# Graph-convolution stages of a four-stage fp32 network: biases added by a matmul, values split straight from PSUM, self weights from one masked multiply-sum

## The chip, the cores and the metric

The kernel runs on one core of one Trainium2 chip, as one launch. The metric is the device time of the launch in microseconds; lower is better. A core has five instruction streams that matter here: TensorE (PE in the rows; PEld is its weight load), VectorE (DVE), ScalarE (ACT), GpSimd (POOL) and SyncE (SP), which issues the DMAs. Each works through its own instructions in order; semaphores order them against each other.

## The reference

Four graph and attention layers follow each other on x (64 x 128 x 384, fp32) with an adjacency matrix per batch item; after each comes a residual and a layer norm. The change concerns the second and the fourth, which are the same computation with two layers and with one:

```python
def layer(h, params):
    u = jnp.einsum('bid,bjd->bij', h, h) / temper
    a = jax.nn.softmax(u, axis=-1)
    delta = a * adjacency_matrix
    attn = delta / (jnp.sum(delta, axis=-1, keepdims=True) + 1e-10)
    hl = h @ wl.T + b_l
    hs = h @ ws.T + b_s
    hr = h @ wr.T + b_r
    diag_a = jnp.diagonal(attn, axis1=1, axis2=2)
    ctx = (jnp.einsum('bij,bjd->bid', attn * upper, hl) + diag_a[..., None] * hs
           + jnp.einsum('bij,bjd->bid', attn * lower, hr))
    ...
    o = (ctx - mean) / jnp.sqrt(var + LN_EPS) * g + beta
    return (jax.nn.relu(o), None)
...
x = _layernorm(x + _L1_gnn_ref(...), axis=-1)
```

The biases are not zero in the inputs.

## The kernel before

The program is four stages one behind the other: gat_phase (called the first stage), digcn_phase with two layers (the two-layer stage), mha_phase, and digcn_phase with one layer (the one-layer stage). Each is written by hand, engine by engine: every engine has a function half, which lists its steps for one visit, and halves runs it over all visits in a loop. A visit is one layer on a pair of batch items. 64 items are 16 iterations of two pairs, so a cycle (one iteration) has 2 visits per layer: the two-layer stage has 16 x 4 = 64 visits, k = 0, 1 for layer 0 of the two pairs and k = 2, 3 for layer 1; the one-layer stage has 16 x 2 = 32.

An fp32 product is made from parts in the type fp32r: a value v is split into hi (rounded) and lo = v - hi, and the products hi x hi, lo x hi and hi x lo are summed in PSUM (split_product, line 147; nine matmuls of 128x384 for a 384-deep product).

In digcn_phase a visit is, on TensorE: scores (six fp32 matmuls into us, from h_f), project for jobs 0 to 3 (upper and lower values of the two items), the transposes of the next visit's h (open_visit, into tp), jobs 4 and 5 (self values), and attend (attention times values, into cx). The jobs' results go to pj, a ring of three PSUM slots: job j may start when slot j % 3 has been emptied.

```python
if j in (1, 2):
    after(pe, self_taken, GB * (v - 1) + j)
else:
    after(pe, f32_taken, LO_JOBS * v + (j - RING + 1 if j else 0))
```

How a value gets from pj into attend: VectorE adds the bias and writes an fp32 copy v_f (take_f32, line 1139), ScalarE rounds it to v_hi (take_hi, line 996), VectorE subtracts to v_lo (take_lo, line 1144). The next visit's h goes a like way: ScalarE copies tp to h_f (line 982) and h_f to h_hi (line 991), VectorE makes h_lo (line 1118). The biases v_bias are loaded broadcast over the partitions.

The weight of an item on itself is dself = (diagonal of e_s) x (diagonal of the adjacency): VectorE takes each by a multiply-sum with the identity (diagonal, line 1130; adjacency_diagonal, line 1113, once per pair), then multiplies the two (line 1134). ScalarE scales the self values by it (line 1006) and the self bias (line 1002), GpSimd adds these (g_own, line 939).

GpSimd also makes two masks from the adjacency (lines 901 and 903), the masked exponentials g_au (line 918), the powers of the norms, and the scale and shift rows of a finished pair (g_t, lines 926 and 932). VectorE closes the visit before at the start of each visit (close_sums to shift: g_part, g_cn, g_stats, g_mv, g_vs, g_nm), and for a finished pair takes the residual g_y and the statistics of the output; g_yv adds 1e-5 to the variance (line 1204).

SP loads the constants at the start of each stage; the counter c_loaded tells when all have landed.

## Time and profile before

| | us |
|---|---|
| median of 3 runs | 3232.73 |
| lowest, highest run | 3231.74, 3233.54 |
| span of the profiled execution | 3235.8 |
| two-layer stage, about | 920 to 1925 |
| one-layer stage, about | 2655 to the end |

| engine | busy us in the profile | share of the span |
|---|---|---|
| TensorE matmul | 2945.2 | 91% |
| VectorE | 2753.8 | 85% |
| ScalarE | 1838.6 | 57% |
| GpSimd | 1312.6 | 41% |

Matmuls overlap in the pipeline, so their busy time is not a sum of their durations. Busy shares are means over stages with different limits; what a change in one stage is worth is read from that stage. Names in the rows carry the stage's letter: g_v_lo is v_lo of a graph stage (the first stage has one too, with its own lines), mh_ belongs to mha_phase. "L1144" is a line of the program before. In rows of one engine, "[0.96 <-ACT g_h_f L982]" is the time that the engine stood idle before the row and what ended it.

### The profile page before, as it was taken

Reading aid. Unit: us, or ns where it says so; the run is one execution under the profiler, and the core shown is the slowest. Engines: PE = TensorE matmul, PEld = TensorE weight load, DVE = VectorE, ACT = ScalarE, POOL = GpSimd, SP = SyncE. Lnnn points to the kernel's source line nnn. Section 1 sums busy time; section 2 is a strip of 40 time slices with the busy share of each in tenths; the row PEclk is TensorE's granted clock in tenths of the full one; section 3 lists DMA queues with packets and bytes.
Section 4 is the critical chain, followed back from the end, with each engine's and each line's share of the span. In section 5 each row is a group of like instructions: output and inputs, shape, how many; then the busy total and the mean of one; then the engine's idle time right before and its main releaser. Section 6 shows DMA issues by size and latency. Waiting matters only on the chain. (4 is left out here: it accounts for less than half of the span.)

```text
span 3235.8 us, 66893 instructions
## 1 busy us (share of the span) xinstructions
PE 2945.2 (91%) x21760; PEld 2838.8 (88%) x21760; DVE 2753.8 (85%) x6342; ACT 1838.6 (57%) x4723; POOL 1312.6 (41%) x1282
## 2 busy tenths in 40 slices
PE   8999999999979999999899968999999978988886
PEld 8999999999979899899899868888888868877885
...
DMA packets 124127, 136.98 MB, mean 42 GB/s; under 512 B 8098, under 2 KB 124066, under 8 KB 124068
## 3 DMA queue, kind: packets, MB, share of 16 engines
...
q8 instruction: 33, 0.54, 0.1%
...
## 5 line engine op out<-in xcount | busy, mean ns | idle before, releaser
L147 PE MATMUL g_pj<-g_w_hi,g_h_hi 128*128 128x384 f32 x2112 | 735.5, 348 | 16.9 <-DVE g_v_f L1139 14.2
L147 PE MATMUL g_pj<-g_w_hi,g_h_lo 128*128 128x384 f32 x2112 | 712.9, 338 | 0.0
L147 PE MATMUL g_pj<-g_w_lo,g_h_hi 128*128 128x384 f32 x2112 | 485.1, 338 | 0.0
L147 PEld LDWEIGHTS g_pj<-g_w_hi,g_h_hi 128*128 128x128 f32 x2112 | 397.6, 188 | 30.2 <-DVE g_v_f L1139 27.1
L147 PEld LDWEIGHTS g_pj<-g_w_hi,g_h_lo 128*128 128x128 f32 x2112 | 397.9, 188 | 0.0
L147 PEld LDWEIGHTS g_pj<-g_w_lo,g_h_hi 128*128 128x128 f32 x2112 | 379.6, 188 | 0.0
L1507 POOL TENSOR_TENSOR mh_a_s<-mh_e_s,mh_rd 128x512 f32<-128x512 f32 x192 | 194.5, 1040 | 422.9 <-DVE mh_rd L1657 422.9
L996 ACT ACTIVATE g_v_hi<-g_v_f 128x384 fp32r<-128x384 f32 x384 | 196.9, 522 | 271.4 <-DVE g_v_f L1139 270.9
L939 POOL TENSOR_TENSOR g_own<-g_vself,g_bself 128x384 f32<-128x384 f32 x192 | 244.2, 1275 | 260.6 <-ACT g_vself L1006 260.6
L1144 DVE TENSOR_TENSOR g_v_lo<-g_v_f,g_v_hi 128x384 fp32r<-128x384 f32 x384 | 325.7, 865 | 7.7 <-ACT g_v_hi L996 6.4
L1565 ACT ACTIVATE mh_e_s<-mh_a_s,mh_nb 128x128 f32<-128x128 f32 x768 | 297.4, 397 | 7.9 <-DVE mh_nb L1639 7.9
L147 PE MATMUL g_pj<-g_h_hi,g_w_hi 128*128 128x256 f32 x1152 | 289.7, 281 | 2.4 <-DVE g_h_hi L484 2.4
L147 PE MATMUL g_pj<-g_h_hi,g_w_lo 128*128 128x256 f32 x1152 | 289.4, 281 | 0.0
L147 PE MATMUL g_cx<-g_v_hi,g_a_hi 128*128 128x386 f32 x384 | 151.6, 395 | 131.1 <-DVE g_a_lo L1149 102.3
L418 ACT ACTIVATE g_g_hi<-g_pj 128x512 fp32r<-128x512 f32 x192 | 114.7, 598 | 214.6 <-PE g_pj L147 214.6
L908 POOL TENSOR_TENSOR g_rr<-g_vs,mhalf_c 128x2 f32<-128x2 f32 x96 | 67.3, 701 | 380.7 <-DVE g_vs L1177 380.7
L147 PEld LDWEIGHTS g_pj<-g_h_hi,g_w_hi 128*128 128x128 f32 x1152 | 217.4, 189 | 2.8 <-DVE g_h_hi L484 2.8
L351 POOL TENSOR_TENSOR g_sd<-g_vs,half_c 128x2 f32<-128x2 f32 x64 | 44.5, 695 | 429.8 <-DVE g_vs L515 429.8
L147 PEld LDWEIGHTS g_pj<-g_h_hi,g_w_lo 128*128 128x128 f32 x1152 | 217.7, 189 | 0.0
L147 PEld LDWEIGHTS g_cx<-g_v_hi,g_a_hi 128*128 128x128 f32 x384 | 81.5, 212 | 153.1 <-issue 149.0
L1139 DVE TENSOR_TENSOR g_v_f<-g_pj,g_v_bias 128x384 f32<-128x384 f32 x384 | 207.8, 549 | 4.7 <-DMA g_b_row<-in_L_gnn_ln_b 2.2
L1118 DVE TENSOR_TENSOR g_h_lo<-g_h_f,g_h_hi 128x768 fp32r<-128x768 f32 x96 | 119.0, 1240 | 103.1 <-ACT g_h_hi L991 103.1
...
## 6 DMA issues: line engine op xcount, KB each, us to landing
...
```

Of the source, the lines that this page charges most:

```text
L147: last = pe.matmul(out, a, b, start=(first and i == 0), stop=(close and i == len(products) - 1))
L351: pool.tensor_tensor(sd[:], vs[:], half_c[:], ALU.pow).then_inc(sd_ready, 1)
L418: i = act.activation(g_hi[:, j], pj[:, j % RING, :].rearrange("p (w b s) -> p w b s", w=2, b=GB), ACT.Copy)
L908: pool.tensor_tensor(rr[:], vs[:], mhalf_c[:], ALU.pow).then_inc(rr_ready, 1)
L939: pool.tensor_tensor(own[:, b], vself[:, b], bself[:, b], ALU.add).then_inc(own_ready, 1)
L996: act.activation(v_hi[:, j // 2, j % 2, 0:H], v_f[:, j // 2, j % 2], ACT.Copy).then_inc(hi_ready, 1)
L1118: dve.tensor_tensor(h_lo[p][:], h_f[:], h_hi[p][:].bitcast(F32), ALU.subtract).then_inc(h_ready, 1)
L1139: dve.tensor_tensor(v_f[:, j // 2, j % 2], pj[:, j % RING, 0:H], v_bias[:, 3 * l + j % 2], ALU.add).then_inc(f32_taken, 1)
L1144: dve.tensor_tensor(v_lo[:, j // 2, j % 2, 0:H], v_f[:, j // 2, j % 2], v_hi[:, j // 2, j % 2, 0:H].bitcast(F32), ALU.subtract).then_inc(l ...
L1507: pool.tensor_tensor(a_s[b][:, heads], e_s[b][:, heads], rd[b][:, heads].unsqueeze(2).broadcast_to([P, HJ, S]), ALU.mult).then_inc(p_ready, 1)
L1565: act.activation(e_s[b][:, h], a_s[b][:, h], ACT.Exp, bias=nb[b][:, h:h + 1], accum_out=esum[b][:, h:h + 1]).then_inc(e_ready, 1)
```

## The change

Only digcn_phase is edited.

- Biases of the upper and lower values: each of jobs 0 to 3 begins with a tenth matmul, a stationary block of ones times b_parts, which holds the rounded bias in row 0, the remainder in row 32 and zeros elsewhere. b_raw is zeroed, its rows 0 and 32 are loaded for each bias, and VectorE makes b_rnd and b_parts from it once per stage; the first job of a stage waits for that (dconst). The first stage adds its bias in such a way already (lines 618 to 621 and 665).
- The fp32 copy v_f is gone: ScalarE rounds v_hi from pj, and VectorE subtracts v_lo from pj. The slot of the ring is free when v_lo is made (lo_taken).
- In layer 0, h_hi and h_lo are made from tp in PSUM, one instruction per item; h_f is still made, for the scores.
- GpSimd makes a third mask, the adjacency's diagonal; the multiply-sum of e_s with it gives dself at once. adjacency_diagonal and the product are gone.
- g_yv moves to ScalarE (out_variance, a Copy with bias 1e-5).
- The self bias is loaded apart (s_bias); SP's adjacency load waits for the masks.

```diff
-        v_bias = m.sb("v_bias", [3 * L, H])
+        s_bias = m.sb("s_bias", [L, H])
+        b_raw = m.sb("b_raw", [2 * L, H])
+        b_rnd = m.sb("b_rnd", [2 * L, H], F32R)
+        b_parts = m.sb("b_parts", [2 * L, H], F32R)
+        ones = m.sb("ones", [P], F32R)
...
             def load_adj(it, p, a=adj_t, at=None):
-                after(sp, adjd_ready, GB * (2 * it + p - 1))
+                after(sp, mask_ready, 2 * it + p - 1)
...
+            sp.wait_ge(dconst, 1)
             for i in range(L):
-                for w, a in enumerate((b_up, b_low, b_self)):
-                    sp.dma_start(v_bias[:, 3 * i + w], a[i].partition_broadcast(P)).then_inc(c_loaded, 16)
+                for w, a in enumerate((b_up, b_low)):
+                    for row in (0, 32):
+                        sp.dma_start(b_raw[row:row + 1, 2 * i + w], a[i].unsqueeze(0)).then_inc(c_loaded, 16)
+                sp.dma_start(s_bias[:, i], b_self[i].partition_broadcast(P)).then_inc(c_loaded, 16)
...
+                    pool.affine_select(out=masks[p][:, :, 2, :], in_=adjin[p][:], compare_op=ALU.is_equal, fill=0.0,
+                                       base=0, pattern=[[0, GB], [-1, S]], channel_multiplier=1).then_inc(mask_ready, 1)
...
-            def open_hi(p, v):
-                act.wait_ge(f_ready, v + 1)
-                act.activation(h_hi[p][:], h_f[:], ACT.Copy).then_inc(hh_ready, 1)
+            def open_hi(l, p, v):
+                if l == 0:
+                    for b in range(GB):
+                        i = act.activation(h_hi[p][:, :, b], tp[:, b, 0:H].rearrange("p (c s) -> p c s", c=KC), ACT.Copy)
+                else:
+                    act.wait_ge(f_ready, v + 1)
+                    i = act.activation(h_hi[p][:], h_f[:], ACT.Copy)
+                i.then_inc(hh_ready, 1)
 
             def take_hi(j, v):
-                act.wait_ge(f32_taken, LO_JOBS * v + j + 1)
+                act.wait_ge(pj_ready, JOBS * v + j + 1)
                 after(act, cx_ready, v)
-                act.activation(v_hi[:, j // 2, j % 2, 0:H], v_f[:, j // 2, j % 2], ACT.Copy).then_inc(hi_ready, 1)
+                act.activation(v_hi[:, j // 2, j % 2, 0:H], pj[:, j % RING, 0:H], ACT.Copy).then_inc(hi_ready, 1)
...
+            def out_variance(it, p):
+                act.wait_ge(ymv_ready, GB * (2 * it + p + 1))
+                act.activation(yv[:].unsqueeze(2), ymv[:, :, 1:2], ACT.Copy, bias=1e-5).then_inc(yv_ready, 1)
...
             def diagonal(it, p, v):
                 dve.wait_ge(e_ready, GB * (v + 1))
-                for b in range(GB):
-                    dve.tensor_tensor_reduce(junk[:, b], e_s[:, b], ident[:], 1.0, 0.0, ALU.mult, ALU.add,
-                                             diag[:, b:b + 1]).then_inc(diag_ready, 1)
-                dve.wait_ge(diag_ready, GB * (v + 1))
-                dve.wait_ge(adjd_ready, GB * (2 * it + p + 1))
-                dve.tensor_tensor(dself[p][:], diag[:], adj_d[p][:], ALU.mult).then_inc(d_ready, 1)
-
-            def take_f32(j, l, v):
-
-                dve.wait_ge(pj_ready, JOBS * v + j + 1)
-                dve.tensor_tensor(v_f[:, j // 2, j % 2], pj[:, j % RING, 0:H], v_bias[:, 3 * l + j % 2],
-                                  ALU.add).then_inc(f32_taken, 1)
+                dve.wait_ge(mask_ready, 2 * it + p + 1)
+                for b in range(GB):
+                    i = dve.tensor_tensor_reduce(junk[:, b], e_s[:, b], masks[p][:, b, 2], 1.0, 0.0, ALU.mult, ALU.add,
+                                                 dself[p][:, b:b + 1])
+                i.then_inc(d_ready, 1)
 
             def take_lo(j, v):
                 dve.wait_ge(hi_ready, LO_JOBS * v + j + 1)
-                dve.tensor_tensor(v_lo[:, j // 2, j % 2, 0:H], v_f[:, j // 2, j % 2],
-                                  v_hi[:, j // 2, j % 2, 0:H].bitcast(F32), ALU.subtract).then_inc(lo_ready, 1)
+                dve.tensor_tensor(v_lo[:, j // 2, j % 2, 0:H], pj[:, j % RING, 0:H],
+                                  v_hi[:, j // 2, j % 2, 0:H].bitcast(F32), ALU.subtract).then_inc(lo_taken, 1)
...
             def project(j, it, l, p, v):
                 if j == 0:
                     pe.wait_ge(h_ready, v + 1)
-
+                    if first(v):
+                        pe.wait_ge(dconst, 8)
                 if j in (1, 2):
                     after(pe, self_taken, GB * (v - 1) + j)
                 else:
-                    after(pe, f32_taken, LO_JOBS * v + (j - RING + 1 if j else 0))
+                    after(pe, lo_taken, LO_JOBS * v + (j - RING + 1 if j else 0))
...
+                if s < 2:
+                    pe.matmul(pj[:, j % RING, 0:H], ones[:], b_parts[:, 2 * l + s], start=True, stop=False)
```

What stands in a row changes at three places. On VectorE, in a visit of the one-layer stage (its last one), from the self weights to the last split; before:

```order
L1134 TENSOR_TENSOR g_dself<-g_diag,g_adj_d 128x2
L1139 TENSOR_TENSOR g_v_f<-g_pj,g_v_bias 128x384
L1202 BN_AGGR g_ymv<-g_ystats 128x2 x2
L1204 TENSOR_SCALAR g_yv<-g_ymv 128x2
L1139 TENSOR_TENSOR g_v_f<-g_pj,g_v_bias 128x384
L1144 TENSOR_TENSOR g_v_lo<-g_v_f,g_v_hi 128x384 x2
L1139 TENSOR_TENSOR g_v_f<-g_pj,g_v_bias 128x384
L1144 TENSOR_TENSOR g_v_lo<-g_v_f,g_v_hi 128x384
L1149 TENSOR_TENSOR g_a_lo<-g_au,g_a_hi 128x512
L1144 TENSOR_TENSOR g_v_lo<-g_v_f,g_v_hi 128x384
```

And VectorE at the same place after the change (ISA is the multiply-sum, the second one its result):

```order
L1148 ISA g_junk,g_dself<-g_e_s,g_masks 128x128
L1148 ISA g_dself 128x1
L1154 TENSOR_TENSOR g_v_lo<-g_pj,g_v_hi 128x384
L1212 BN_AGGR g_ymv<-g_ystats 128x2 x2
L1154 TENSOR_TENSOR g_v_lo<-g_pj,g_v_hi 128x384 x2
L1159 TENSOR_TENSOR g_a_lo<-g_au,g_a_hi 128x512
L1154 TENSOR_TENSOR g_v_lo<-g_pj,g_v_hi 128x384
```

The first g_v_lo has moved to where the second g_v_f stood, and three of the four now come before g_a_lo without a g_v_f between them. On ScalarE, the same visit from the first split to the self bias, before (g_tn is the norm of the visit before):

```order
L996 ACTIVATE g_v_hi<-g_v_f 128x384
L1033 ACTIVATE g_tn<-g_cn,g_nm,g_rr 128x384 x2
L996 ACTIVATE g_v_hi<-g_v_f 128x384 x2
L1027 ACTIVATE g_a_hi<-g_au 128x512
L1002 ACTIVATE g_bself<-g_v_bias,g_dself 128x384 x2
```

And ScalarE there after the change:

```order
L1003 ACTIVATE g_v_hi<-g_pj 128x384
L1040 ACTIVATE g_tn<-g_cn,g_nm,g_rr 128x384 x2
L1003 ACTIVATE g_v_hi<-g_pj 128x384
L1050 ACTIVATE g_yv<-g_ymv 128x2
L1003 ACTIVATE g_v_hi<-g_pj 128x384
L1034 ACTIVATE g_a_hi<-g_au 128x512
L1009 ACTIVATE g_bself<-g_s_bias,g_dself 128x384 x2
```

g_yv has come between the second and the third g_v_hi. On TensorE, job 0 behind the scores of the two-layer stage, before:

```order
L1297 MATMUL g_us<-g_h_f 128x128 x6
L147 MATMUL g_pj<-g_w_hi,g_h_hi 128x384
L147 MATMUL g_pj<-g_w_hi,g_h_lo 128x384
L147 MATMUL g_pj<-g_w_hi,g_h_hi 128x384
L147 MATMUL g_pj<-g_w_hi,g_h_lo 128x384
```

And TensorE there after the change:

```order
L1302 MATMUL g_us<-g_h_f 128x128 x6
L1326 MATMUL g_pj<-g_b_parts,g_ones 128x384
L147 MATMUL g_pj<-g_w_hi,g_h_hi 128x384
L147 MATMUL g_pj<-g_w_hi,g_h_lo 128x384
L147 MATMUL g_pj<-g_w_hi,g_h_hi 128x384
```

The bias matmul stands first in the job; the nine others follow as before.

## Rows read from the trace of the kernel before

**Rows 1.** busy time in the one-layer stage: us, then each engine with its instructions

```profile
2655.00:3236.00 581.00, 475.61 (x2732) 455.87 (x2731) 525.61 (x1201) 323.53 (x679) 313.00 (x319) 0.95 0.17 51
```

**Rows 2.** TensorE in order of time, scores alone: start us, us, what

```profile
1418.78 1.39 PE L1297 MATMUL g_us<-g_h_f 128*128 128x128 f32 x11
...
1436.90 1.39 PE L1297 MATMUL g_us<-g_h_f 128*128 128x128 f32 x11
...
1450.51 1.39 PE L1297 MATMUL g_us<-g_h_f 128*128 128x128 f32 x11
...
1480.38 1.50 PE L1297 MATMUL g_us<-g_h_f 128*128 128x128 f32 x12
...
2668.92 2.93 PE L1297 MATMUL g_us<-g_h_f 128*128 128x128 f32 x12 [0.96 <-ACT g_h_f L982]
...
3201.37 1.50 PE L1297 MATMUL g_us<-g_h_f 128*128 128x128 f32 x12
```

**Rows 3.** waits, one-layer, then two-layer: who for whom, us, times, longest

```profile
PE g_cx L147 <- DVE g_a_lo L1149: 67.3, 31, 2.4
...
PE g_cx L147 <- DVE g_a_lo L1149: 35.0, 15, 2.3
...
PE g_cx L147 <- issue: 28.8, 16, 2.4
```

**Rows 4.** chain that ended last, one-layer: start us, us, what

```profile
2890.61 1.34 PE g_us L1297 x12
2891.95 6.33 PE g_pj L147 x36
```

**Rows 5.** VectorE in order of time, the same visit

```profile
2890.71 1.75 DVE L1190 SCALAR_TENSOR_TENSOR g_y<-g_t,g_xres 128x768 f32<-128x768 f32 x1
...
2892.38 0.28 DVE L1113 CUSTOM_DVE_ANT_0 g_junk_adj<-adjin,ident 128x128 f32<-128x128 f32 x1
...
2892.81 0.14 DVE L1153 SCALAR_TENSOR_TENSOR g_part<-g_esum,g_cx 128x2 f32<-128x2 f32 x1
...
2897.69 0.58 DVE L1134 TENSOR_TENSOR g_dself<-g_diag,g_adj_d 128x2 f32<-128x2 f32 x1
...
2898.19 0.54 DVE L1139 TENSOR_TENSOR g_v_f<-g_pj,g_v_bias 128x384 f32<-128x384 f32 x1
...
2898.93 1.85 DVE L1204 TENSOR_SCALAR g_yv<-g_ymv 128x2 f32<-128x2 f32 x1
...
2901.16 2.67 DVE L1144 TENSOR_TENSOR g_v_lo<-g_v_f,g_v_hi 128x384 fp32r<-128x384 f32 x2
```

**Rows 6.** GpSimd in order of time, the same visit

```profile
2898.89 1.85 POOL L926 TENSOR_TENSOR g_t<-g_tn,g_g_row 128x768 f32<-128x768 f32 x1
```

**Rows 7.** single lines: duration ns min/median/max, first and last start us

```profile
L1144 DVE TENSOR_TENSOR g_v_lo<-g_v_f,g_v_hi x384: 540/553/2243, 934.6 to 3216.2; 128x384 fp32r<-128x384 f32 x192
...
L496 DVE TENSOR_TENSOR g_v_lo<-g_pj,g_v_hi x128: 547/553/558, 25.9 to 903.5; 128x384 fp32r<-128x384 f32 x128
...
L420 ACT ACTIVATE g_v_hi<-g_pj x128: 491/492/512, 25.3 to 902.5; 128x384 fp32r<-128x384 f32 x128
...
L665 PE MATMUL g_pj<-g_b_parts,g_ones x128: 335/336/341, 23.4 to 900.5; 128*128 128x384 f32 x128
```

**Rows 8.** ScalarE in order of time, two visits of the two-layer stage

```profile
1443.67 1.06 ACT L996 ACTIVATE g_v_hi<-g_v_f 128x384 fp32r<-128x384 f32 x2
...
1457.19 0.93 ACT L996 ACTIVATE g_v_hi<-g_v_f 128x384 fp32r<-128x384 f32 x2
```

**Rows 9.** one tile of the first stage: duration ns, first and last start us

```profile
L618 DVE CAST g_b_rnd<-g_b_raw x1: 764/764/764, 16.3 to 16.3; 128x768 fp32r<-128x768 f32 x1
...
L621 DVE TENSOR_TENSOR g_b_parts<-g_b_raw,g_b_rnd x1: 947/947/947, 17.8 to 17.8; 1x768 fp32r<-1x768 f32 x1
```

**Rows 10.** start of the two-layer stage in order of time

```profile
931.30 0.56 DVE L1139 TENSOR_TENSOR g_v_f<-g_pj,g_v_bias 128x384 f32<-128x384 f32 x1 [2.17 <-DMA g_b_row<-in_L_gnn_ln_b]
...
933.80 0.81 PE L1289 MATMUL g_tp<-ident,xin 128*128 128x128 f32 x6
```

More of the change, by code:

```diff
@@ L732, in digcn_phase @@
         xres = [m.sb(f"xres{p}", [GB, H]) for p in range(2)]
-        adj_d = [m.sb(f"adj_d{p}", [GB]) for p in range(2)]
-        masks = [m.sb(f"masks{p}", [GB, 2, S]) for p in range(2)]
+        masks = [m.sb(f"masks{p}", [GB, 3, S]) for p in range(2)]
         h_f = m.sb("h_f", [KC, GB, S])
@@ L890, in _ @@
                     sp.wait_ge(stored[p], base + 16 * NIT + 16)
-        CONSTS = 3 * L + 4
+        CONSTS = 5 * L + 4
         @block.gpsimd
@@ L918, in attention @@
                     i = pool.tensor_tensor(au[:, b], (e_t if l else e_s)[:, b].unsqueeze(1).broadcast_to([P, 2, S]),
-                                           masks[p][:, b], ALU.mult)
+                                           masks[p][:, b, 0:2], ALU.mult)
                 i.then_inc(au_ready, 1)
@@ L1064, in half @@
                     take_transposed(it, k // 2, k % 2)
+                if k < 2 and not first(it):
+                    out_variance(it - 1, k)
                 take_hi(2, v)
@@ L1089, in last @@
                 norm(NIT - 1, L - 1, 1, n * NIT - 1)
+                out_variance(NIT - 1, 0)
                 output(NIT - 1, 0)
+                out_variance(NIT - 1, 1)
                 output(NIT - 1, 1)
             open_visit(0, 0)
-            open_hi(0, 0)
+            open_hi(0, 0, 0)
             split_weights(0)
@@ L1100, in _ @@
         def _(dve):
+            dve.memset(b_raw[:], 0.0).then_inc(dconst, 1)
             dve.memset(v_hi[:, :, :, H:HE].bitcast(F32), 1.0).then_inc(dconst, 1)
             dve.memset(v_lo[:, :, :, H:HE].bitcast(F32), 0.0).then_inc(dconst, 1)
+            dve.memset(b_parts[:].bitcast(F32), 0.0).then_inc(dconst, 1)
+            dve.tensor_copy(ones[:], shared.ones_f[:]).then_inc(dconst, 1)
             def split_weights(l):
@@ L1107, in split_weights, with open_visit @@
                     dve.tensor_tensor(w_lo[:, w], raw[:, w], w_hi[:, w].bitcast(F32), ALU.subtract).then_inc(w_ready, 1)
-            def adjacency_diagonal(it, l, p):
+            def open_visit(l, p, v):
+                dve.wait_ge(hh_ready, v + 1)
                 if l == 0:
-                    dve.wait_ge(mask_ready, 2 * it + p + 1)
                     for b in range(GB):
-                        dve.tensor_tensor_reduce(junk_adj[:, b], adjin[p][:, b], ident[:], 1.0, 0.0, ALU.mult, ALU.add,
-                                                 adj_d[p][:, b:b + 1]).then_inc(adjd_ready, 1)
-            def open_visit(p, v):
-                dve.wait_ge(hh_ready, v + 1)
-                dve.tensor_tensor(h_lo[p][:], h_f[:], h_hi[p][:].bitcast(F32), ALU.subtract).then_inc(h_ready, 1)
+                        i = dve.tensor_tensor(h_lo[p][:, :, b], tp[:, b, 0:H].rearrange("p (c s) -> p c s", c=KC),
+                                              h_hi[p][:, :, b].bitcast(F32), ALU.subtract)
+                else:
+                    i = dve.tensor_tensor(h_lo[p][:], h_f[:], h_hi[p][:].bitcast(F32), ALU.subtract)
+                i.then_inc(h_ready, 1)
             def row_max(it, l, p, v):
@@ L1270, in last @@
                 out_shift(NIT - 1, 1)
-            adjacency_diagonal(0, 0, 0)
-            open_visit(0, 0)
+            open_visit(0, 0, 0)
             split_weights(0)
             dve.wait_ge(c_loaded, 16 * CONSTS)
+            dve.tensor_copy(b_rnd[:], b_raw[:]).then_inc(dconst, 1)
+            dve.wait_ge(dconst, 6)
+            dve.tensor_copy(b_parts[0:1], b_raw[0:1]).then_inc(dconst, 1)
+            dve.tensor_tensor(b_parts[32:33], b_raw[32:33], b_rnd[32:33].bitcast(F32), ALU.subtract).then_inc(dconst, 1)
             halves(dve, L, half, last)
@@ L1318, in project @@
                 w = 3 * l + s
+                if s < 2:
+                    pe.matmul(pj[:, j % RING, 0:H], ones[:], b_parts[:, 2 * l + s], start=True, stop=False)
                 split_product(
                     pe, pj[:, j % RING, 0:H], [h_hi[p][:, c, b] for c in range(KC)], [h_lo[p][:, c, b] for c in range(KC)],
-                    [w_hi[:, w, c] for c in range(KC)], [w_lo[:, w, c] for c in range(KC)]).then_inc(pj_ready, 1)
+                    [w_hi[:, w, c] for c in range(KC)], [w_lo[:, w, c] for c in range(KC)], first=(s == 2)).then_inc(pj_ready, 1)
             def attend(v):
@@ L1325, in attend @@
                 pe.wait_ge(a_ready, v + 1)
-                if first(v):
-                    pe.wait_ge(dconst, 2)
                 for b in range(GB):
-                    pe.wait_ge(lo_ready, LO_JOBS * v + 2 * (b + 1))
+                    pe.wait_ge(lo_taken, LO_JOBS * v + 2 * (b + 1))
                     i = split_product(pe, cx[:, b, 0:HE], [a_hi[:, b, s] for s in range(2)], [a_lo[:, b, s] for s in range(2)],
```

26 lines of the change are left out of this document (6 added, 20 removed).

## The prediction

> **What bounds the kernel now.** The edit touches only the two graph-convolution stages, the two-layer one and the one-layer one (called so below), so I looked first at the stages' shares, then at the time per visit, then at what ends TensorE's waits. A visit is one pass of a layer over two batch items: scores, six projections (jobs 0 to 5), the transposes for the next visit, the attention product. There are 64 visits in the two-layer stage and 32 in the one-layer stage.
>
> In the one-layer stage VectorE is busy 525.6 of 581 us, TensorE 475.6 [rows 1]. The starts of the scores give the length of a visit. One-layer: (3201.37 - 2668.92) / 31 = 17.18 us. Two-layer: four visits make a cycle, from 1418.78 to 1480.38 = 61.60 us, but unevenly: 18.12, then 13.61, and 29.87 for the next two [rows 2]. Where do the long ones wait? The longest wait of TensorE is in front of the attention product g_cx, for VectorE's g_a_lo: 31 times in the one-layer stage, 67.3 us or 2.2 us each; in the two-layer stage 15 times for g_a_lo and 16 times for something that shows as issue [rows 3], 31 waits in 64 visits, two of four in a cycle. So 13.61 us is a visit in which TensorE waits for nothing that counts, and I take it as TensorE's own length of a visit. The other lengths are VectorE's.
>
> Why VectorE is late is seen in one visit [rows 5]. The scores begin at 2890.61 [rows 4], and VectorE begins to close the visit before (g_part) only at 2892.81, 2.20 us later, behind g_y and the adjacency diagonal. Then g_yv, a 128x2 instruction, takes 1.85 us, and two g_v_lo take 2.67 us. The first lies exactly over GpSimd's g_t, 1.85 us from 2898.89 [rows 6], the others over the next such instruction. The same g_v_lo takes 0.553 us at the median and 2.243 at most [rows 7]: VectorE is held there by GpSimd, not computing.
>
> **The change part by part, on VectorE.** Start to start in that visit. (a) The fp32 copy g_v_f goes: four instructions of about 0.47 us (2898.19 to the start of the next), 1.9 us. (b) The adjacency diagonal goes: 2892.38 to 2892.81, 0.43 us. (c) The product g_dself goes: 2897.69 to 2898.19, 0.50 us; the masked sums in front of it stay. (d) g_yv goes to ScalarE: 2898.93 to 2900.69, 1.76 us [rows 5]. (e) g_v_lo now reads PSUM. The first stage has just this instruction, from PSUM: 0.547 / 0.553 / 0.558 us at least / median / most, against 0.540 / 0.553 / 2.243 for the one from SBUF [rows 7]. So it costs the same and is never held, though GpSimd works in that stage too: the two that took 2.67 us take about 1.0, 1.7 us saved. (f) g_h_lo from PSUM in two halves: no row; between two of the 0.55 us and the 1.15 us it takes now, nothing either way. Sum: 1.9 + 0.43 + 0.50 + 1.76 + 1.7 = 6.3 us of 17.2. VectorE falls to about 10 us of work a visit and stops being the bound.
>
> Against (e) speaks the Trainium skill's page "VectorE: DVE Perf Modes": its section on the TRN2 errata gives a PSUM source 62 cycles more than an SBUF one (120 against 58), and "Rules for kernel authors" offers a copy to SBUF first where many operations follow. By that figure, an estimate, each g_v_lo would cost some 0.06 us more, and the kernel some 6 us, since only the first of a visit lies on the path below. The equal medians of [rows 7] decide against it.
>
> **On TensorE.** Each of jobs 0 to 3 gets one more matmul, 128x384. The first stage has the same instruction, 0.336 us at the median [rows 7]; but matmuls overlap, and the 36 of four jobs, of the same shape, pass in 6.33 us [rows 4], 0.176 us each. Four make 0.70 us a visit, all of it on the path once TensorE is the bound: 13.61 + 0.70 = 14.3 us.
>
> **On ScalarE, GpSimd and SP.** ScalarE reads PSUM for g_v_hi and no longer waits for g_v_f; it gains g_yv and one start for the second half of g_h_hi. It is busy 323.5 of 581 us [rows 1], so this costs nothing; under 1 us a visit if that cover failed. Its new wait, for VectorE's g_ymv, stands between the second and the third g_v_hi; g_ymv follows the first g_v_lo at once, and the third g_v_hi has until job 5 asks for its slot, some 11 us into the visit. GpSimd (313.0 of 581 us [rows 1]) gains a third mask in visits that open layer 0, ahead of g_au. In the visit shown g_au was done when g_t began, 8.3 us in [rows 4, 6]; g_a_hi and g_a_lo need it before 12.3 us, when job 5 ends: nothing. SP's adjacency load waits for that mask now instead of the diagonal, which is earlier; nobody waits for it.
>
> **What is late next.** The ring of three PSUM slots. Job 3 needs slot 0 back. Before, g_v_f freed it at once; now it is held until ScalarE has made g_v_hi and VectorE g_v_lo, and that g_v_lo stands behind the diagonal sums. Job 3 asks for it 1.34 us after the scores begin [rows 4] plus three jobs of 10 x 0.176, at 6.6 us. In the one-layer visit the second g_v_f stands at this place, at 2898.19, 7.58 us after the scores [rows 4, 5]. Without (a)'s first copy, (b) and (c), 1.4 us earlier: 6.2, done at 6.7. A wait of about 0.15 us. In two of the two-layer visits ScalarE norms the visit before (g_tn) ahead of the first g_v_hi, which so begins 6.77 us after the scores at 1436.90 and 6.68 us after those at 1450.51 [rows 2, 8]. What goes in front brings it forward by 0.47 us, in the first of them by (b) too; then come g_v_hi, 0.49 us [rows 7], and g_v_lo, 0.55: 6.9 and 7.25 against 6.6 and (with 0.14 us for transposing the exponentials) 6.75. I take waits of 0.15, 0.35 and 0.5 us, and for the fourth visit, where ScalarE waits for those transposes before it norms and the second slot is late, 0.6, an estimate of the same size without a row: 1.6 us a cycle, bounds 0 and 4.
>
> **Stage starts.** The first job now waits for the bias parts: the small loads must land, then three VectorE instructions follow. The first stage has them at half the two-layer width: 0.764 and 0.947 us [rows 9], and a copy that I take at 0.7; doubled, 4.8 us. In the two-layer stage the constants landed at 931.30, where g_v_f was released, and four jobs were done at 933.80 [rows 10]. After: 931.3 + 4.8 + 4 x 1.76 = 943.1, so +9.3. (There are 14 loads in place of 10, but four broadcasts in place of eight; I leave the landing where it is, give or take 3 us.) One-layer: half the width, I take half, +4.7. Together +14, bounds 8 and 20.
>
> **Sum.** One-layer: 14.3 + 0.15 = 14.45, saving 2.73 x 31 = 85 us. Two-layer: 4 x 14.3 + 2 x 0.14 + 1.6 = 59.1 against 61.6, saving 2.5 x 15.5 cycles = 39. Starts: 14 lost. Net 110 us. The profiled span is 3235.8, the median of the runs 3232.73, 3 us less: 3235.8 - 110 = 3126 in a profile, 3123 as a median. Best case with no slot waits and short starts: 89 + 64 - 8 = 145, or 3088. Worst case of the same story, one-layer visits of 15.0 and cycles of 61.2 with long starts: 68 + 6 - 20 = 54, or 3179.
>
> **Rivals.** (A) The ring becomes the bound. If VectorE does not come forward, because g_y stays held by GpSimd's g_own and the small instructions by its masks and g_au, job 3 waits 1.2 us in every visit: one-layer 15.5, saving 52; a cycle 62.3, costing 11; starts 14. Net -27: 3206. For it: g_y takes 1.75 us [rows 5] and stands right in front of the closing work. Against: what goes is 1.4 us ahead of that slot in any case. (B) The wait in front of g_cx stays, because g_a_lo still has two SBUF inputs and is held behind g_t just as g_v_lo was, and the last g_v_lo stands behind it. Then the 2.2 us wait [rows 3] stays in all one-layer visits and two of each cycle: one-layer 16.5, saving 21; a cycle 61.9, costing 5; starts 14. That is +-0 at 3231; it turns slower from there on, if the hold also catches the third visit of a cycle (35 us), at 3266. The point from which it decides is 12.3 us into a visit, where job 5 ends. Against: in the visit shown most of the 6.3 us that go stood in front of it, so that it comes before or just behind the first g_t and could sit out the second with job 5 still running. The Trainium skill's page "SBUF — State Buffer", section "SBUF: two separate sides", calls the port that VectorE shares with GpSimd an exclusive lock, taken by a VectorE instruction with two SBUF inputs against a GpSimd one that reads SBUF; by it g_a_lo would be held as B says, and the 2.243 us of [rows 7] agree. (C) TensorE's own length is the bound, and none of its waits shrinks: 96 visits of four matmuls, 384 x 0.176 = 68 us, and 14 for the starts, 3314. Against it stand the waits of [rows 3], which VectorE ends; for it the visit of 13.61 us, which does become slower by 0.7, and the sum has that in it.
>
> **How the numbers follow.** Forecast 0.83; A 0.08; B 0.06, two thirds of it slower; C 0.03. Predicted time 3123. The range takes in the forecast's bounds and part of A: 3085 to 3190. About 0.2%, 6.5 us, is what a measurement can tell from no change: faster 0.91, same 0.02, slower 0.07.
>
> **What would show it.** In the profile after: one-layer visits of 14.3 to 14.6 us between scores, cycles of four visits near 59 us; no wait of TensorE before g_cx; small waits before g_pj, released by g_v_lo; every g_v_lo near 0.55 us; VectorE busy some 10 us a visit; job 0 of the two-layer stage starting near 936. I am wrong if g_v_lo is held over g_t although it reads PSUM, if waits at g_pj exceed 1 us a visit, or if the bias matmul passes at clearly more than 0.176 us.

## The result and the profile after

The changed kernel takes 3120.73 us (median of 4 runs, 3120.46 to 3123.25), beside 3232.4 us for the kernel before on the same chip: ratio 0.9655, 95% interval 0.9643 to 0.9666. It is 112 us faster; 110 were forecast. The profiled execution has a span of 3118.8 us, 117.0 less than the one before.

TensorE is now the bound of the one-layer stage. Two rows of busy time over the same stretch in the middle of that stage, the kernel before first (us, then PE, PEld, DVE, ACT and POOL with instruction counts, granted clock, DMA share, GB/s):

```profile
2700.00:3080.00 380.00, 324.27 (x1844) 312.19 (x1843) 355.60 (x815) 216.63 (x460) 216.68 (x220) 0.95 0.17 53
```

```profile
2700.00:3080.00 380.00, 380.00 (x2350) 378.98 (x2349) 331.27 (x752) 266.80 (x614) 267.38 (x295) 1.00 0.21 65
```

TensorE went from 324 to 380 of 380 us. The distance from one visit's scores to the next, kernel after, gives the length of a visit, as [rows 2] did before; the first five rows span a two-layer cycle, the last two a one-layer visit:

```profile
1411.09 1.50 PE L1302 MATMUL g_us<-g_h_f 128*128 128x128 f32 x12
...
1425.34 1.50 PE L1302 MATMUL g_us<-g_h_f 128*128 128x128 f32 x12
...
1440.39 1.50 PE L1302 MATMUL g_us<-g_h_f 128*128 128x128 f32 x12
...
1454.89 1.50 PE L1302 MATMUL g_us<-g_h_f 128*128 128x128 f32 x12
...
1469.86 1.50 PE L1302 MATMUL g_us<-g_h_f 128*128 128x128 f32 x12
...
2902.91 1.50 PE L1302 MATMUL g_us<-g_h_f 128*128 128x128 f32 x12
...
2917.15 1.50 PE L1302 MATMUL g_us<-g_h_f 128*128 128x128 f32 x12
```

One-layer visits are 14.24 us, each of 30 in a row. The four visits of a two-layer cycle have medians of 14.25, 15.03, 14.50 and 14.97 us, and the mean cycle of the stage is 58.73 us. From scores to scores the account of the 117 us is: 30 one-layer visits, 516.6 to 427.2, -89; the two-layer visits from the third on, -42; the first and second visit of the two-layer stage +11.4 and +2.2, the first of the one-layer stage +7.5; the ends of the stages and the rest -7.

TensorE's waits, kernel after (who for whom: us, times, longest):

```profile
PE g_pj L1326 <- DVE g_b_parts L1280: 14.4, 2, 9.4
PE g_pj L1326 <- DVE g_v_lo L1154: 11.9, 16, 4.3
...
PE g_pj L147 <- DVE g_v_lo L1154: 4.4, 16, 0.9
...
PE g_cx L147 <- issue: 1.2, 1, 1.2
```

The waits of [rows 3] before g_cx are all gone: the one wait of 1.2 us that is left lies in the first stage, which the change doesn't touch. In their place stand the two kinds that were forecast: for slots (job 3 in the second visit of a cycle, job 4 in the fourth) and for the bias parts at the two stage starts.

### The profile page after: what moved, and what is told of

Same layout as the page of the kernel before. It is cut to its first block and busy times, and to the rows that moved or that the text cites. A ratio compares the mean times of both kernels' runs of the same rounds, so it can differ in the third digit from the quotient of the medians.

```text
span 3118.8 us, 66783 instructions
## 1 busy us (share of the span) xinstructions
PE 2948.3 (95%) x22144; PEld 2867.8 (92%) x22144; DVE 2425.6 (78%) x5618; ACT 1843.3 (59%) x4851; POOL 1295.2 (42%) x1346
## 5 line engine op out<-in xcount | busy, mean ns | idle before, releaser
L147 PE MATMUL g_pj<-g_w_hi,g_h_hi 128*128 128x384 f32 x2112 | 720.0, 341 | 4.4 <-DVE g_v_lo L1154 4.4
L1154 DVE TENSOR_TENSOR g_v_lo<-g_pj,g_v_hi 128x384 fp32r<-128x384 f32 x384 | 209.4, 553 | 168.1 <-ACT g_v_hi L1003 166.7
L941 POOL TENSOR_TENSOR g_own<-g_vself,g_bself 128x384 f32<-128x384 f32 x192 | 200.5, 1048 | 172.8 <-ACT g_vself L1013 172.8
L1003 ACT ACTIVATE g_v_hi<-g_pj 128x384 fp32r<-128x384 f32 x384 | 180.4, 483 | 88.6 <-PE g_pj L147 88.3
L147 PE MATMUL g_pj<-g_h_lo,g_w_hi 128*128 128x256 f32 x1152 | 199.6, 281 | 0.0
L1040 ACT ACTIVATE g_tn<-g_cn,g_nm,g_rr 128x384 f32<-128x384 f32 x192 | 125.3, 701 | 96.9 <-DVE g_nm L1192 96.9
L493 DVE TENSOR_TENSOR g_g_lo<-g_pj,g_g_hi 128x512 fp32r<-128x512 f32 x192 | 132.8, 692 | 55.4 <-ACT g_g_hi L418 55.4
L1559 ACT ACTIVATE mh_at<-mh_rb 128x512 f32<-128x512 f32 x192 | 107.6, 597 | 105.4 <-PE mh_rb L1820 105.4
```

Of the source, the lines that this page charges most:

```text
L147: last = pe.matmul(out, a, b, start=(first and i == 0), stop=(close and i == len(products) - 1))
L493: i = dve.tensor_tensor(g_lo[:, j].rearrange("p w b s -> p (w b s)"), pj[:, j % RING, :], g_hi[:, j].bitcast(F32).rearrange("p w b s -> p ...
L941: pool.tensor_tensor(own[:, b], vself[:, b], bself[:, b], ALU.add).then_inc(own_ready, 1)
L1003: act.activation(v_hi[:, j // 2, j % 2, 0:H], pj[:, j % RING, 0:H], ACT.Copy).then_inc(hi_ready, 1)
L1040: i = act.activation(tn[:, b], cn[:, b], ACT.Identity, scale=rr[:, b:b + 1], bias=nm[:, b:b + 1])
L1154: dve.tensor_tensor(v_lo[:, j // 2, j % 2, 0:H], pj[:, j % RING, 0:H], v_hi[:, j // 2, j % 2, 0:H].bitcast(F32), ALU.subtract).then_inc(lo ...
```

## The experiments

Twelve kernels were run, each against the kernel before on one chip per group. In the later groups the kernel before took 3236.0 to 3236.6 us, beside 3232.4 in the first, so differences of less than 4 us between groups say nothing; visits from scores to scores agree to some 0.03 us. All losses and gains below are against 3120.7 us. The one-layer visit is a median, the two-layer cycle the mean of 14 cycles of the profile.

| run | median us | ratio to before (95%) | against after | one-layer visit | two-layer cycle |
|---|---|---|---|---|---|
| changed kernel | 3120.7 | 0.9655 (0.9643 to 0.9666) | | 14.24 | 58.73 |
| e1_f32_copy | 3213.0 | 0.9927 (0.9910 to 0.9943) | +92 | 16.12 | 61.02 |
| e7_values_alone | 3169.7 | 0.9792 (0.9776 to 0.9808) | +49 | 14.78 | 60.68 |
| e2_self_back | 3146.0 | 0.9720 (0.9704 to 0.9736) | +25 | 14.50 | 59.71 |
| e3_yv_back | 3122.3 | 0.9644 (0.9628 to 0.9660) | +2 | 14.24 | 58.73 |
| e4_h_back | 3132.7 | 0.9681 (0.9666 to 0.9696) | +12 | 14.25 | 59.28 |
| e12_copy_unused | 3144.2 | 0.9718 (0.9703 to 0.9733) | +23 | 14.24 | 60.14 |
| e5_no_bias | 3061.7 | 0.9460 (0.9444 to 0.9476) | -59 | 13.51 | 56.95 |
| e6_bias_twice | 3181.0 | 0.9831 (0.9814 to 0.9847) | +60 | 14.99 | 60.87 |
| e8_early_bias | 3111.2 | 0.9615 (0.9599 to 0.9631) | -10 | 14.25 | 58.71 |
| e9_hi_first | 3099.9 | 0.9579 (0.9563 to 0.9595) | -21 | 14.24 | 57.42 |
| e10_both | 3090.1 | 0.9549 (0.9536 to 0.9562) | -31 | 14.25 | 57.42 |
| e11_second_late | 3089.8 | 0.9549 (0.9536 to 0.9562) | -31 | 14.25 | 57.42 |

**The copy put back.**

```diff
+def take_f32(j, v):
+    dve.wait_ge(pj_ready, JOBS * v + j + 1)
+    dve.tensor_tensor(v_f[:, j // 2, j % 2], pj[:, j % RING, 0:H], zrow[:], ALU.add).then_inc(f32_taken, 1)
 # take_hi and take_lo read v_f[:, j // 2, j % 2]; PE waits for f32_taken
```

> The changed kernel, with the fp32 copy of the values put back: VectorE copies each of jobs 0 to 3 from PSUM (plus a row of zeros, the bias still comes by the matmul) at the places of the kernel before, g_v_hi and g_v_lo read that copy in SBUF, and the copy frees the slot. Theory (VectorE now has about 4 us to spare in a visit of 14.24, and each part of the change alone is enough to bring it near TensorE): the copy (1.9 us) and the hold of g_v_lo by GpSimd (1.7 us) come back, VectorE gets to about 13.6 us, and only the last g_a_lo and g_v_lo come some 0.5 to 1 us late for g_cx: +0.7 us in 31 one-layer visits, +1.2 in a two-layer cycle, about +40 us over the changed kernel, 3130 to 3190. Rival (each part of VectorE's 6.3 us carries its share of the gain): 3.6 of 6.3, about +65. Rival (the split from PSUM is the whole gain): +112, back to 3232. The test is the sum with the next run: if parts add up, this loss and the loss of the next make the whole 112; if there is slack, their sum is much less.

**The other parts put back, values and bias kept** (the edits of the next two runs and of e4_h_back together).

> The changed kernel with everything but the values and the bias matmul put back: the adjacency diagonal and the product g_dself on VectorE, g_yv on VectorE, g_h_hi and g_h_lo from g_h_f. Theory: VectorE goes from 10 us to about 13 of work a visit, under TensorE's 14.24, but the first g_v_lo comes 0.5 to 0.9 us later: the one-layer visit has 0.97 us to spare there (g_v_lo ends at 2908.52, job 3 begins at 2909.49), the two-layer one nothing. And g_yv, held over g_t, makes the second slot up to 0.4 us late in 62 visits. About +50 us, 3145 to 3195. Rival (shares): 2.7 of 6.3 us, +48, told apart only by the sum with the run of the fp32 copy (shares: the two make 112; slack: clearly less). Rival (the values' part alone is worth nothing while g_yv and the diagonals stand): +112.

The theory fell on the first and held on the second: 3213 lies outside 3130 to 3190, 3170 in the middle of 3145 to 3195. The test that was to decide, the sum 92 + 49 = 141 against 112, was wrongly set up: both kernels still have the bias matmul and the longer starts, so the two losses don't share out 112 us. e5_no_bias (below) puts the bias matmul, with a part of the starts, at 59 us where TensorE is the bound, which would make it 171. But with both parts back VectorE could be the bound again and the matmul lie in its waits, and that kernel wasn't run. So it stays open whether the parts add up or stand in for each other, and what share each has. TensorE's waits show that they act at different places: with the other parts back it waits for slots of the ring (31.8 us in the two-layer stage, before job 3), with the copy back it waits before g_cx (1.2 us of the row lie in the first stage):

```profile
PE g_cx L147 <- issue: 88.5, 63, 2.3
```

Why the copy costs 92: groups of VectorE and GpSimd instructions in the one-layer stage, count, busy us and mean ns. The kernel before, the kernel after and e1_f32_copy:

```profile
L1144 DVE TENSOR_TENSOR g_v_lo<-g_v_f,g_v_hi 128x384 fp32r<-128x384 f32 x88 | 83.1, 964 | 0.0
...
L1204 DVE TENSOR_SCALAR g_yv<-g_ymv 128x2 f32<-128x2 f32 x22 | 40.7, 1850 | 0.7
...
L1149 DVE TENSOR_TENSOR g_a_lo<-g_au,g_a_hi 128x512 fp32r<-128x512 f32 x22 | 14.9, 679 | 0.0
L1209 DVE SCALAR_TENSOR_TENSOR g_ynm<-g_ymv,g_yr 128x2 f32<-128x2 f32 x22 | 3.3, 149 | 0.0
```

```profile
L1154 DVE TENSOR_TENSOR g_v_lo<-g_pj,g_v_hi 128x384 fp32r<-128x384 f32 x105 | 58.3, 555 | 26.7 <-ACT g_v_hi L1003 25.5
L1217 DVE SCALAR_TENSOR_TENSOR g_ynm<-g_ymv,g_yr 128x2 f32<-128x2 f32 x27 | 48.5, 1796 | 0.0
...
L1159 DVE TENSOR_TENSOR g_a_lo<-g_au,g_a_hi 128x512 fp32r<-128x512 f32 x26 | 34.9, 1342 | 0.0
...
L928 POOL TENSOR_TENSOR g_t<-g_tn,g_g_row 128x768 f32<-128x768 f32 x26 | 48.0, 1846 | 0.0
```

```profile
L1162 DVE TENSOR_TENSOR g_v_lo<-g_v_f,g_v_hi 128x384 fp32r<-128x384 f32 x96 | 123.1, 1302 | 0.0
L1167 DVE TENSOR_TENSOR g_a_lo<-g_au,g_a_hi 128x512 fp32r<-128x512 f32 x24 | 53.9, 2246 | 0.0
...
L931 POOL TENSOR_TENSOR g_t<-g_tn,g_g_row 128x768 f32<-128x768 f32 x24 | 51.8, 2158 | 0.0
```

A g_v_lo from SBUF takes 1302 ns there, one from PSUM 555: 3.0 us a visit for four, and g_a_lo 0.9 more, where I had put 1.7 for the hold as it was in the kernel before (964). GpSimd pays too, 2158 for 1846. Expected was a VectorE that comes 0.5 to 1 us late for g_cx. In order of time in a one-layer visit of e1_f32_copy, scores at 2903.13:

```profile
2914.43 2.32 DVE L1167 TENSOR_TENSOR g_a_lo<-g_au,g_a_hi 128x512 fp32r<-128x512 f32 x1
```

```profile
2916.85 0.41 PE L147 MATMUL g_cx<-g_v_hi,g_a_hi 128*128 128x386 f32 x1 [1.40 <-issue]
```

g_a_lo ends at 2916.75, and g_cx begins 13.72 us into the visit, for 12.12 after the change. Its second half, behind the last g_v_lo (ends at 2918.04), costs another 0.28: 1.88 in all. To split work from hold, the copy without its use:

```diff
 def take_lo(j, v):
     dve.wait_ge(hi_ready, LO_JOBS * v + j + 1)
+    dve.tensor_tensor(v_f[:, j // 2, j % 2], pj[:, j % RING, 0:H], zrow[:], ALU.add)
     dve.tensor_tensor(v_lo[:, j // 2, j % 2, 0:H], pj[:, j % RING, 0:H],
```

> The changed kernel with four idle copies: right ahead of each g_v_lo VectorE copies the same slot from PSUM to g_v_f, which nobody reads; g_v_hi and g_v_lo still read the slot. It has the fp32 copy's work (1.9 us a visit) without g_v_lo reading SBUF, so without its hold by GpSimd. The run with the copy in use lost 92 us, more than its work and the 1.7 us of hold that the prediction allowed. Theory (most of that is the hold of the SBUF instructions, not work): only the first g_v_lo is 0.5 us later, which costs nothing in a one-layer visit (0 to 0.2 us) and some 1.3 us in a two-layer cycle: +23 us (12 to 35). Rival (VectorE's time itself): as the copy in use, +92 us, one-layer visits near 16.1.

```profile
2700.00:3080.00 380.00, 380.00 (x2348) 378.93 (x2347) 354.14 (x856) 269.03 (x613) 270.68 (x296) 1.00 0.21 63
```

As expected: +23, and nearly all of it in the two-layer stage. In the row, VectorE is as busy as in the kernel before (354 of 380 us), and TensorE does not lose a moment in the one-layer stage. So VectorE's time by itself costs nothing there, and the 55 us that e1_f32_copy loses in 30 one-layer visits go with g_v_lo reading SBUF, or with the place of the copies in VectorE's order, which this run didn't keep. The 23 us are not a part of the 92. They are waits for slots, since the slot is now freed behind the copy:

```profile
PE g_pj L1330 <- DVE g_v_lo L1158: 22.4, 32, 4.7
...
PE g_pj L147 <- DVE g_v_lo L1158: 11.8, 16, 1.4
```

After the change these are 11.9 and 4.4 us. In e1_f32_copy, where the copy itself frees the slot, they are down to one of 0.3 us.

**Self weights put back.**

```diff
-dve.tensor_tensor_reduce(junk[:, b], e_s[:, b], masks[p][:, b, 2], 1.0, 0.0, ALU.mult, ALU.add, dself[p][:, b:b + 1])
+dve.tensor_tensor_reduce(junk[:, b], e_s[:, b], ident[:], 1.0, 0.0, ALU.mult, ALU.add, diag[:, b:b + 1])
+dve.tensor_tensor(dself[p][:], diag[:], adj_d[p][:], ALU.mult)
+# and adjacency_diagonal at the end of a visit
```

> The changed kernel with only the self weights put back as before: the diagonal of the adjacency by two multiply-sums on VectorE, then the product g_dself; the third mask of GpSimd goes. Theory: 0.50 us stands ahead of the first g_v_lo again, and 0.43 us ahead of the closing work in visits of layer 0. One-layer visits have 0.97 us to spare in front of job 3: no change, 14.24. In the two-layer stage the second, third and fourth visit of a cycle already wait for that slot: +0.9, +0.5 and 0 to 0.5, some 1.6 us in 16 cycles, +25 us (15 to 35). Rival (VectorE's time still counts everywhere): +0.93 us also in the one-layer stage, +29 there, +55 to +75 in all. Rival (nothing waits for it): within 5 us.

The sum came out, its parts did not: the first visit of a cycle lost 0.45 and the second 0.43 us, the third and fourth next to nothing, and the one-layer visit 0.26, where I saw 0.97 us to spare. In order of time in a one-layer visit of this run, scores at 2909.86:

```profile
2915.92 0.54 DVE L1165 TENSOR_TENSOR g_v_lo<-g_pj,g_v_hi 128x384 fp32r<-128x384 f32 x1
```

```profile
2916.52 0.45 PE L1340 MATMUL g_pj<-g_b_parts,g_ones 128*128 128x384 f32 x1
```

The first g_v_lo ends 6.60 us into the visit, for 5.61 after the change, job 3 begins at 6.66, for 6.58, and the transposes behind it at 8.53, for 8.31. A one-layer visit has both the 0.50 and the 0.43 us ahead of that g_v_lo, and together they use up the 0.97.

**g_yv put back.**

```diff
+dve.tensor_scalar(yv[:].unsqueeze(2), ymv[:, :, 1:2], 1e-5, None, ALU.add)
-act.activation(yv[:].unsqueeze(2), ymv[:, :, 1:2], ACT.Copy, bias=1e-5)
```

> The changed kernel with only g_yv put back on VectorE, behind the first g_v_lo. Theory: it lies over GpSimd's g_t again and lasts until that ends, so the second g_v_lo ends near 2912.1 where job 4 asks for the slot at 2911.8: 0.3 to 0.5 us in each of 62 visits (all one-layer ones, two of four in a cycle), the one-layer visit at 14.5 to 14.8, +25 us in all (0 to 60). Rival (VectorE's time still counts): +1.76 us in 62 visits, +109. Rival (covered): within 5 us, one-layer visit 14.24.

The second rival held: +2 us is within what a measurement can tell, and the one-layer visit stays at 14.24. In order of time in a one-layer visit of this run:

```profile
2910.43 0.33 DVE L1206 TENSOR_SCALAR g_yv<-g_ymv 128x2 f32<-128x2 f32 x1
...
2911.41 1.85 POOL L928 TENSOR_TENSOR g_t<-g_tn,g_g_row 128x768 f32<-128x768 f32 x1
```

The same instruction that took 1.85 us [rows 5] takes 0.33: it now stands ahead of g_t instead of over it, where the theory had put it.

**g_h_hi and g_h_lo from g_h_f again.**

```diff
-act.activation(h_hi[p][:, :, b], tp[:, b, 0:H]...)   # and h_lo from tp, in two halves
+act.activation(h_hi[p][:], h_f[:], ACT.Copy)         # and h_lo from h_f, in one
```

> The changed kernel with g_h_hi and g_h_lo of layer 0 made from g_h_f in SBUF again, in one instruction each. Theory (as the prediction: nothing either way): within 5 us. Rival (g_h_lo, with two SBUF inputs, is held over GpSimd's g_own, and job 0 of the next visit waits for it): up to 1 us in the 64 visits that are followed by one of layer 0, +20 to +60.

Between the two: +12, of which the two-layer stage has 8.7 (the second visit of a cycle is 15.53 for 15.03), the one-layer visit nothing. TensorE's waits of this run, and VectorE and GpSimd in order of time at such a second visit, scores at 1074.33:

```profile
PE g_pj L1315 <- DVE g_v_lo L1143: 19.4, 16, 4.3
```

```profile
1072.36 0.94 DVE L1124 TENSOR_TENSOR g_h_lo<-g_h_f,g_h_hi 128x768 fp32r<-128x768 f32 x1
...
1075.89 0.56 DVE L1157 TENSOR_TENSOR g_cn<-g_cx,g_own 128x384 f32<-128x384 f32 x1 [0.36 <-POOL g_own L941]
```

```profile
1072.38 3.48 POOL L941 TENSOR_TENSOR g_own<-g_vself,g_bself 128x384 f32<-128x384 f32 x2
```

GpSimd at the same place in the kernel after (scores at 1014.43):

```profile
1011.80 1.02 POOL L941 TENSOR_TENSOR g_own<-g_vself,g_bself 128x384 f32<-128x384 f32 x1
```

The wait for the slot was 11.9 us after the change. Here g_h_lo, from SBUF, and g_y behind it lie over GpSimd's two g_own, and it is GpSimd that is held: the two take 3.48 us together, for 1.02 each. VectorE waits 0.36 us for the second, g_nm ends 5.39 us into the visit for 4.89, and job 3 pays, not job 0 as the rival had it. The other 3.3 us lie outside that stage and aren't explained; they are less than groups of runs differ by.

**The bias matmul left out, and doubled.**

```diff
-    pe.matmul(pj[:, j % RING, 0:H], ones[:], b_parts[:, 2 * l + s], start=True, stop=False)
```

> The changed kernel without the bias matmul and without job 0's wait for the bias parts (VectorE still makes them): the biases of the upper and the lower branch are left out of the result. Theory (TensorE is the bound of a one-layer visit, and the matmul passes at 0.176 us): one-layer visit 13.54, -0.70 in 31 visits. In the two-layer stage job 3 asks for its slot 0.53 us earlier and meets the same g_v_lo, so a cycle loses only 1.3 to 2.8 us of wait-free time, I take 1.6; the starts give back some 7. In all -55 us (-45 to -75). Rival (the slots set the visit, the matmul lies in a wait): one-layer visit 14.24, only the starts, -7. Rival (its cost is its whole record, 0.336 us): -1.34 us a visit, -110 or more.

```diff
     pe.matmul(pj[:, j % RING, 0:H], ones[:], b_parts[:, 2 * l + s], start=True, stop=False)
+    pe.matmul(pj[:, j % RING, 0:H], ones[:], zeros[:], start=False, stop=False)
```

> The changed kernel with a second matmul of the same shape, onto zeros, behind each bias matmul. Theory: one-layer visit +0.70 to 14.94; in the two-layer stage the added time lies partly in the waits for slots that are there (0.8, 0.26 and 0.55 us in the second to the fourth visit): a cycle +1.5 of the 2.8; with the starts +47 us (40 to 70). Rival (hidden): within 5 us. Rival (0.336 us each): one-layer visit 15.58, +110 or more.

The visits came as expected, both totals within their ranges. Visits of 13.51, 14.24 and 14.99 us: 0.73 and 0.75 for four, 0.18 to 0.19 each, all of it on the path. In the two-layer stage part of it lies in the waits for slots (a cycle -1.78 and +2.14, not 2.9).

**An earlier start, and another order on ScalarE.**

```diff
-sp.wait_ge(dconst, 1)            # loads of b_raw wait for its memset
-dve.wait_ge(c_loaded, 16 * CONSTS)
-dve.tensor_copy(b_rnd[:], b_raw[:])
+dve.wait_ge(b_loaded[l], 64)     # b_raw rows first in SP's order
+dve.tensor_copy(b_rnd[32:33, s], b_raw[32:33, s])   # layer by layer, ahead of split_weights
```

> The changed kernel with the start of a stage mended: the bias rows are loaded first, with a semaphore of their own and without the wait for the memset of g_b_raw (which goes, only the two loaded rows are read); VectorE rounds them row by row, the first layer's ahead of g_w_lo, the second layer's behind it, in place of after all constants. Theory (the starts cost about 21 us because job 0 waits 9.37 us for the bias parts and then runs two jobs at the lower clock level): job 0 of the two-layer stage begins near 927 in place of 934.99, job 3 near 933 in place of 942.88: -10 us (6 to 12), the one-layer stage half, -15 us in all (-8 to -18). Rival (the constants at 931 and GpSimd's first masks set the end of the first visit anyway): within 4 us.

```diff
-if not urgent:
-    take_hi(0, v)
+take_hi(0, v)
+if k == 3:
+    take_hi(1, v)
 ...
 if has_prev:
     norm(pi, pl, pp, v - 1)
-if urgent:
-    take_hi(0, v)
-take_hi(1, v)
+if k != 3:
+    take_hi(1, v)
```

> The changed kernel with another order on ScalarE in the two-layer stage: the first g_v_hi always ahead of norming the visit before, and in the fourth visit the second g_v_hi ahead of the transposed exponentials. Theory (the waits in front of job 3 of the second visit and job 4 of the fourth are for g_v_hi, which stands behind g_tn on ScalarE): the first g_v_lo ends near 6.3 us into the second visit, ahead of the 6.6 that job 3 wants; the cycle falls from 58.73 to about 57.3, -22 us (-12 to -25), the one-layer stage is unchanged. Rival (VectorE itself is late there, held by GpSimd over g_y and g_nm): the waits stay, within 4 us. Rival (g_tn comes later and the transposes for the next visit wait): slower by 5 to 10 us.

Both theories held, the first near the small end of its range: job 0 began at 928.32 for 927, job 3 at 935.17 for 933. The first visits of the two stages fell from 27.9 to 20.1 and from 23.4 to 20.0 us. The second run's cycle is 14.25, 14.25, 14.47, 14.45: both waits are gone, so they were ScalarE's order and not VectorE. In the kernel after, ScalarE and then VectorE and TensorE at this place, second visit of a cycle, scores at 1014.43:

```profile
1019.32 1.31 ACT L1040 ACTIVATE g_tn<-g_cn,g_nm,g_rr 128x384 f32<-128x384 f32 x2 [2.73 <-DVE g_nm L1192]
1020.53 0.85 ACT L1003 ACTIVATE g_v_hi<-g_pj 128x384 fp32r<-128x384 f32 x2
```

```profile
1021.03 0.56 DVE L1154 TENSOR_TENSOR g_v_lo<-g_pj,g_v_hi 128x384 fp32r<-128x384 f32 x1 [0.79 <-ACT g_v_hi L1003]
```

```profile
1021.65 0.44 PE L1326 MATMUL g_pj<-g_b_parts,g_ones 128*128 128x384 f32 x1 [0.48 <-DVE g_v_lo L1154]
```

ScalarE idles 2.73 us for g_nm, the last 1.6 of them with a slot ready that it could round (in a one-layer visit the first g_v_hi begins 3.29 us behind the scores, here that is 1017.72); job 3 then waits for g_v_lo. With both edits, and with the second layer's bias parts later:

> The changed kernel with both mends: the bias rows loaded and rounded early, and ScalarE's first g_v_hi ahead of norming. They act at different places (the starts of the two stages; the second and fourth visit of a cycle), so the gains add: -9.5 and -20.8 us, 3090 (3086 to 3094). Rival (the one hides the other): 3100.

> As the run with both mends, with the second layer's bias parts made behind the fourth g_v_lo of the first visit in place of ahead of its diagonal sums. In the run with early bias rows these three instructions (930.74 to 933.16) stood ahead of the diagonal, and job 3 began at 935.17. Theory: job 3 begins some 2 us earlier, the first visit of the two-layer stage 18 in place of 20, -2 us: 3088. Rival (ScalarE's g_v_hi or GpSimd's masks set it): no change.

The gains add: 3090.1 us, the fastest kernel here, 4.5% under the kernel before. Moving the second layer's parts gave nothing: TensorE, in order of time at the start of that run's two-layer stage, and the clock there:

```profile
930.81 0.52 PE L1334 MATMUL g_pj<-g_b_parts,g_ones 128*128 128x384 f32 x1
...
933.37 0.34 PE L1334 MATMUL g_pj<-g_b_parts,g_ones 128*128 128x384 f32 x1
...
935.12 0.34 PE L1334 MATMUL g_pj<-g_b_parts,g_ones 128*128 128x384 f32 x1
```

```profile
928.00:931.00 3.00, 3.00 (x11) 3.00 (x10) 2.70 (x6) 0.63 (x4) 1.97 (x4) 0.50 0.05 10
931.00:934.00 3.00, 3.00 (x15) 3.00 (x14) 0.56 (x1) 0.93 (x2) 1.34 (x2) 0.74 0.00 0
934.00:938.00 4.00, 4.00 (x27) 3.97 (x26) 2.02 (x4) 2.74 (x7) 0.00 (x0) 1.00 0.01 4
```

No wait stands between jobs 0 and 3: the jobs themselves are slow, at a granted clock of 0.50 (1.2 GHz), and job 3 begins as job 2 ends. The expectation was read from e8_early_bias, where the clock had risen one job earlier (job 1 took 1.76 us) and job 3 did come behind g_v_lo. In e10_both jobs 0 and 1 were as slow as here, 3.33 and 2.85 us.

## Why the prediction was right, point by point

- **The bound** was read rightly from [rows 1 to 3]: VectorE before, TensorE after. The visit of 13.61 us in [rows 2] was a good measure of TensorE's own length: 13.51 without the bias, 14.24 with it, for 14.3 forecast. The price of 0.176 us from the chain [rows 4], and not the 0.336 us of a record [rows 7], is confirmed by two runs.
- **VectorE's sum was wrong, and it didn't matter.** It was to fall by 6.3 us to about 10; it fell from 355.6 / 380 x 17.2 = 16.1 to 331.3 / 380 x 14.24 = 12.4, by 3.7. Step (e) held: g_v_lo from PSUM 555 ns, 1.6 us a visit for 1.7. Step (d) failed: g_yv's 1.76 us went from VectorE, and g_ynm behind it, also 128x2, rose from 149 to 1796 ns, and g_a_lo from 679 to 1342. In order of time, a one-layer visit of the kernel after:

```profile
2912.67 1.79 DVE L1217 SCALAR_TENSOR_TENSOR g_ynm<-g_ymv,g_yr 128x2 f32<-128x2 f32 x1
```

```profile
2912.61 1.84 POOL L934 TENSOR_TENSOR g_t<-g_t,g_b_row 128x768 f32<-128x768 f32 x1
```

  Both end together, at 2914.46 and 2914.45. GpSimd holds whichever instruction of this kind, with its inputs in SBUF, comes next; I had booked the hold to the instruction that it caught. No run moved or removed g_t: that it is the holder is read from such overlaps, from g_yv's 0.33 us ahead of it in e3_yv_back, and from the time that GpSimd itself loses. The hold costs nothing now, because the last g_v_lo of the visit ends at 2912.67 and g_cx begins at 2915.03. The Trainium skill's page "SBUF — State Buffer", section "SBUF: two separate sides", says of the shared port that the instruction that starts first keeps it and the other waits; 2158 ns for GpSimd's g_t in e1_f32_copy agrees that it works both ways.
- **Step (f)**, nothing either way, is worth some 9 us in the two-layer stage: what was missing is that a g_h_lo from SBUF holds up GpSimd's g_own.
- **Slot waits**: right in sum, wrong in place. Forecast 0.15 in a one-layer visit; there is none, the first g_v_lo ends at 2908.52 and job 3 begins at 2909.49. Forecast 0.15, 0.35, 0.5 and 0.6 in a cycle; measured, with 0.22 for the transposes by e9_hi_first, 0, 0.79, 0.04 and 0.5, 1.3 for 1.6. The second was under-rated because g_nm ended 4.86 us into the visit, for 5.52 before: 0.66 us earlier, where the forecast had 0.90.
- **Stage starts** were mis-sized, 21 us for 14, outside the stated bounds of 8 to 20. The constants landed at 930.99 as taken, the bias parts took 3.9 us for 4.8. But TensorE, in order of time, then ran slowly:

```profile
934.99 0.66 PE L1326 MATMUL g_pj<-g_b_parts,g_ones 128*128 128x384 f32 x1 [9.37 <-DVE g_b_parts L1280]
...
938.33 0.52 PE L1326 MATMUL g_pj<-g_b_parts,g_ones 128*128 128x384 f32 x1
...
941.13 0.34 PE L1326 MATMUL g_pj<-g_b_parts,g_ones 128*128 128x384 f32 x1
```

```profile
934.99:938.30 3.31, 3.31 (x10) 3.31 (x11) 1.07 (x4) 0.00 (x0) 1.65 (x3) 0.50 0.00 0
938.30:941.10 2.80, 2.80 (x11) 2.80 (x11) 0.56 (x1) 0.49 (x1) 0.00 (x0) 0.58 0.00 0
941.10:943.00 1.90, 1.90 (x13) 1.90 (x12) 0.56 (x1) 0.49 (x1) 0.00 (x0) 1.00 0.00 0
```

  After 9.37 us of waiting, jobs 0 and 1 took 3.34 and 2.80 us for the 1.76 taken, at a granted clock of 0.50 and 0.58. The second visit's +2.2 was not foreseen at all: VectorE splits the second layer's weights there, g_v_hi stands behind norming, and job 3 waits 4.27 us for its slot, for 2.03 before, when g_v_f freed it.
- **The sum**: the 110 us forecast became 117 in the profile and 112 between the medians. The profile gains 89 us for 85 in the one-layer stage and 42 for 39 in the two-layer stage, and loses 21 for 14 at the starts. That these 7 us more are made up by 7 us at the ends of the stages and in the rest, which the forecast didn't have, is luck.
- **The rivals**: A's premise holds, g_y still takes 1.75 us over GpSimd's g_own, but g_part begins 0.50 us after the scores for 2.20 before, and one-layer visits have no wait before job 3. B's hold of g_a_lo is real (1342 ns), its consequence is not: g_a_lo ends at 2912.08, 2.9 us ahead of g_cx. C is out, since the waits before g_cx are gone.
